# Graph network on one core: ScalarE's order in the sheaf pass, and the place of a node piece on TensorE

**Profiler page.** How to read it: one execution, slowest core, us unless ns; L and a number is a source line. 1 busy time by engine, 2 the same in 40 slices (tenths; PEclk the granted TensorE clock), 3 DMA queues, 4 the chain that set the end, 5 groups by cost and what they waited for, 6 DMA issues and landing times.

```text
span 11138.5 us, 126967 instructions
## 1 busy us (share of the span) xinstructions
PE 6088.4 (55%) x33212; PEld 5108.2 (46%) x33212; DVE 4531.9 (41%) x11012; ACT 2087.7 (19%) x5704; POOL 7871.8 (71%) x8331
## 2 busy tenths in 40 slices
PE   3555554545555555777777775344444445555555
PEld 3444444434444444666656664333333333333334
DVE  5444444313333334888888785122222222222222
ACT  1000000000000002666666663000000001111111
POOL 4777777677777775766666665777777767777775
PEclk8666666566666666877777776566565556556666
DMA  4111111112222221111111111111111111111111
GB/s 53 30 29 30 30 30 30 29 54 59 58 58 58 59 58 40 42 39 39 38 39 39 38 39 30 28 28 29 28 29 28 29 29 33 33 33 33 33 33 37
DMA packets 573210, 420.63 MB, mean 38 GB/s; under 512 B 399785, under 2 KB 439533, under 8 KB 572989
## 3 DMA queue, kind: packets, MB, share of 16 engines
q0 software_dynamic: 266240, 354.95, 13.9%
q1 hardware_dynamic: 293741, 60.29, 2.7%
q10 hardware_dynamic: 13008, 3.28, 0.2%
HBM read 386.36 MB, written 31.53 MB: 38 GB/s over the span
## 4 chain that ended last, share of the span: by engine, by line
POOL 54%; issue 27%; DVE 11%; PE 4%; ACT 2%; DVEq 2%; DMA 0%; POOLq 0%; ACTq 0%; SPq 0%
POOL ringS L807 28%; POOL dstI L807 14%; POOL srcI L807 13%; PE psA L1157 2%; DVE prod L1517 1%; DVE psB L1517 1%; DVE vecs L1517 1%; DVE vecA L1517 1%; DVEq L2106 1%; PE psB L1157 1%; DVE sc L1661 1%; DVE psA L1517 1%; DVE msg L1517 1%; PE psC L1157 1%; PE psD L1157 1%
## 5 line engine op out<-in xcount | busy, mean ns | idle before, releaser
L807 POOL DMA_INDIRECT ringS<-tab_h,ixS x3328 | 3142.5, 944 | 1241.6 <-issue 1019.7
L1157 PE MATMUL psA<-onehot,msg 128*64 128x128 f32 x6656 | 1435.0, 406 | 1148.9 <-DVE onehot L1517 822.3
L1517 DVE TENSOR_TENSOR acc<-acc,psA 64x128 f32 (+2 forms) x1040 | 293.8, 282 | 4237.4 <-PE psA L1157 4121.7
L1157 PE MATMUL psA<-onehot,ringS 128*65 128x128 f32 (+2 forms) x4992 | 1119.2, 416 | 1638.7 <-DMA ringS<-tab_h,ixS 905.9
L1157 PEld LDWEIGHTS psA<-onehot,msg 128*64 128x64 f32 x6656 | 1299.0, 218 | 1403.5 <-issue 1400.0
L807 POOL DMA_INDIRECT srcI<-tab_h,ixS x1664 | 1574.7, 946 | 507.1 <-issue 507.1
L807 POOL DMA_INDIRECT dstI<-tab_h,ixS x1664 | 1572.1, 945 | 507.1 <-issue 506.8
L1157 PEld LDWEIGHTS psA<-onehot,ringS 128*65 128x65 f32 (+2 forms) x4992 | 1028.4, 258 | 1707.1 <-issue 1706.9
L807 POOL DMA_INDIRECT ringS<-tab_sheaf,ixS x832 | 788.2, 947 | 490.8 <-issue 241.6
L1517 DVE TENSOR_TENSOR onehot<-psD,rel 128x1024 f32<-128x1024 f32 x832 | 1014.8, 1220 | 250.6 <-issue 250.6
L1157 PE MATMUL psA<-onehot,dstI 128*65 128x128 f32 (+2 forms) x2496 | 558.5, 416 | 788.3 <-DMA dstI<-tab_h,ixS 408.5
(11 more groups left out here) (249 smaller groups left out, 8200.6 us busy)
## 6 DMA issues: line engine op xcount, KB each, us to landing
ringS<-tab_h,ixS POOLq DMA_INDIRECT x3328
srcI<-tab_h,ixS POOLq DMA_INDIRECT x1664
dstI<-tab_h,ixS POOLq DMA_INDIRECT x1664
ringS<-tab_sheaf,ixS POOLq DMA_INDIRECT x832
attr<-in_edge_attr SPq DMA_DIRECT2D x207, 64.0 KB
srcI<-tab_sheaf,ixS POOLq DMA_INDIRECT x416
dstI<-tab_sheaf,ixS POOLq DMA_INDIRECT x416
tab_h<-srcI SPq DMA_DIRECT2D x25, 256.0 KB
```

The source lines that it names most:

```text
L807: pool.indirect_dma_start(slot, None, table[:, :], bass.IndirectOffsetOnAxis(ap=index, axis=0))\
L1157: return nc.tensor.matmul(out_, lhsT, rhs, start=start, stop=stop)
L1517: return v.tensor_tensor(out_, a, b, op)
```

**Old kernel.**

- time, median of 3: 11134.86 us (11132.19 to 11145.94)
- the profiled execution's own time: 11140.36 us
- its span: 11138.5 us
- mean granted TensorE clock: 0.656 of full speed

**Reference program.**

```python
def _householder(params):
    A = jnp.zeros(params.shape[:-1] + (D, D), params.dtype)
    A = A.at[..., TI, TJ].set(params) + jnp.eye(D, dtype=params.dtype)
    Q, R = jnp.linalg.qr(A)
    s = jnp.sign(jnp.diagonal(R, axis1=-2, axis2=-1))
    s = jnp.where(s == 0, jnp.ones_like(s), s)
    return Q * s[..., None, :]
...
    xi = xf[col]
    xj = xf[row]
    cat_ve = jnp.concatenate([xi, xj], axis=-1)
    cat_ue = jnp.concatenate([xj, xi], axis=-1)
    Fve = _householder(_mlp(cat_ve, mlp1_w, mlp1_b, mlp2_w, mlp2_b))
    Fue = _householder(_mlp(cat_ue, mlp1_w, mlp1_b, mlp2_w, mlp2_b))
    xjr = xj.reshape(-1, D, H)
    msg = jnp.einsum('eka,ekb,ebh->eah', Fve, Fue, xjr)
    msg = msg * (dis[col] * dis[row])[:, None, None]
    agg = jax.ops.segment_sum(msg.reshape(-1, D * H), col, num_segments=n)
```

**Change tried.** On ScalarE, the copies of the parameters of a group leave the head of the next step and stand in the step that made the group's hidden values, behind the last part of the one-hot and ahead of the root of the norms (`norms`) of the group before. The last part of the one-hot also goes ahead of that root. On VectorE, the first two products of the parameters go ahead of the reciprocal of the norms. On TensorE, the turning of a chunk's sums (`mix3`) moves from the end of the step with s = 3 to the end of the step with s = 4; its input is staged by ScalarE at the end of the step with s = 3, as before.

```diff
--- before.py
+++ after.py
@@ -1075,10 +1075,6 @@
                 ac = Chain(act, act_chain, start)
 
                 def step(hid, vec):
-                    if vec:
-
-                        held(act, act_turns, (sides_taken, vec.nth(NCH + 1)))
-                        parameters(vec.nth(NCH + 1), vec.h, parP, 2 * UT)
                     if hid:
 
                         n = hid.nth(NCH + 1)
@@ -1101,10 +1097,14 @@
                     if hid:
                         hidden(n)
                     if vec:
-                        norms(vec.nth(NCH + 1))
                         ac.wait()
                         nc.scalar.activation(onehot[h][:, :, :], onehot[h][:, :, :], ACT.Relu, bias=1.0,
                                              scale=-1.0).then_inc(onehot_ready[h], 1)
+                    if hid:
+                        held(act, act_turns, (sides_taken, hid.nth(NCH + 1)))
+                        parameters(n, hid.h, parP, 2 * UT)
+                    if vec:
+                        norms(vec.nth(NCH + 1))
 
                 def front(s, j):
                     if s == 3:
@@ -1485,7 +1485,7 @@
                     step(None, None, Group(0, NG - 1))
 
                 skewed_octets(pe, lambda e: step(e, e.before(1) if e.c else None, e.before(3) if e.c > 2 else None), trail,
-                              lambda s, j: mix3(j, B) if s == 3 else None,
+                              lambda s, j: mix3(j, B) if s == 4 else None,
                               lambda s, j: turn_h3(j, B) if s == 1 else None)
 
                 linear(LINEAR, C, {0: (mix4,), 2: (lambda j: turn_h4(j, B),)})
@@ -1682,18 +1682,18 @@
                     p, t = par[hv][:, 0:S, :], vecs[hv][:, 0:S, :, :]
                     q = p if raw is None else raw
                     base, other = t[:, :, 0:4:3, :], t[:, :, 4:6, :]
+                if vec:
+
+                    dve.wait_ge(par_copied, nv)
+                    tt(coefs[:, :, 0:2], q[:, :, 1:3], along(p[:, :, 5], 2, 2), ALU.mult)
+                    ch.add(tt(coefs[:, :, 2], q[:, :, 2], p[:, :, 0], ALU.mult))
+                    vs = ch.value()
                 if mes:
 
                     n, h, xs_, out_, done = mes
                     dve.wait_ge(norm_ready, n)
                     ch.add(v.reciprocal(inverse, sc[2][:, 0:S, :]))
                     ms = ch.value()
-                if vec:
-
-                    dve.wait_ge(par_copied, nv)
-                    tt(coefs[:, :, 0:2], q[:, :, 1:3], along(p[:, :, 5], 2, 2), ALU.mult)
-                    ch.add(tt(coefs[:, :, 2], q[:, :, 2], p[:, :, 0], ALU.mult))
-                    vs = ch.value()
                 if mes:
                     sides = vecs[h][:, 0:S, 0:D, :].rearrange("p (t s) v k -> p t s v k", s=2)
                     scales = inverse.rearrange("p (t s) v -> p t s v", s=2)
```

**Effect.** The edit saved 1.1% of the run time.

| | before | after |
|---|---|---|
| time, median | 11139.35 us (11132.19 to 11145.94, 4 runs) | 11014.67 us (11007.54 to 11016.98, 4 runs) |
| ratio, 95% interval | | 0.9887 (0.987 to 0.9904) |
| span of the profiled execution | 11138.5 us | 11010.9 us |
| mean granted TensorE clock | 0.656 | 0.662 |

The changed kernel is 124.7 us (1.1%) faster. First the page of after: total busy time, and slices, now of 275 us.

A forecast was written before the change was run, and what follows sets the result against it. With VectorE's wait for the copies opened, the chain through TensorE's sums (10.6 us) and VectorE's work (9.7 us) were to bound ordinary steps. Node sums 80 us plus other steps 57 us, about 137 us, gave 10995 us, between 10935 and 11070.

The forecast's parts named there:

- The turned sums: Sheaf pass, step with the node sums (13.84 us): one step later its input is long there; about 3.5 us, 23 times, 80 us.
- Four ordinary steps at 0.4 us each: Sheaf pass, four ordinary steps (10.33 us) in each eight: each gives back 0.4 to 0.5 us, not 1.2.
- the chain from a message through TensorE's sums to the root: Message, TensorE's sums, one-hot, perceptron, copies, root: roughly 10.6 us against VectorE's own 9.7 us; 10 us over alternating steps.
- closer steps would keep TensorE at the faster rate: TensorE, possible extra: sixteen products took 3.64 us after 1.13 us idle, 1.96 us without; no gain put on it.
- The other steps at 0.6 us an octet: Sheaf pass, the others of each eight steps: 0.6 us; with the ordinary ones 2.2 us, 26 times, 57 us.
- VectorE's waits at the loop's end and for the exponent would stay: VectorE in the sheaf pass: these two waits stay as before the change; no gain counted.
- The way to the other side: Root behind copies waiting for TensorE, 0.3 us longer each step, and moved turning delays perceptron as before: 11197 us; slower 0.03.

**Why the prediction was right in the sum and wrong in two of its steps.**

Below, interval s is the time from VectorE's reciprocal of the norms in the step with that s to the next one, as a mean over 22 octets with node pieces; an octet is the eight steps of one turn of the loop.

**The main cause.** Two things in ScalarE's and TensorE's orders held VectorE back, and the change took them out. The turning of the node sums stood ahead of the perceptron on TensorE and waited for a stage that ScalarE made only behind the root and the one-hot; with the turning alone moved one step later the kernel took 11070.9 us, 68.6 us less. The last part of the one-hot, 1.04 us, stood between the root of the norms and the copies of the parameters, and ahead of two node pieces that VectorE waits for, the exponent of a chunk and the root of the chunk's norm; with it moved as well, and nothing else, the kernel took 10965.8 us, a further 105.2 us less. Of these, 4.33 us an octet, 3.01 us came in intervals 5 to 7 and only 0.54 us in the four ordinary intervals 0 to 3. The remaining parts of the change, the early copies and VectorE's products ahead of the reciprocal, cost 48.9 us together, which leaves the 124.7 us measured.

**The forecast was 10995 us, between 10935 and 11070; measured were 11014.7 us.** The sum of 137 us was near, but partly by luck, because its errors cancelled. It had 80 us for the turned sums, 42 us for ordinary steps and 16 us for the others. By the intervals, the changed kernel gained 86 us in the first (3.75 us, 23 times) and 56 us in the last (2.42 us, 23 times), and lost 18 us in the ordinary steps (0.70 us, 26 times).

**The turned sums: right.** The forecast took 3.5 us in each of 23 octets, 80 us. The interval of that step fell from 13.65 to 9.90 us, 3.75 us or 86 us in 23 octets. The place alone gave 2.88 us of it, the one-hot most of the rest.

**Four ordinary steps at 0.4 us each: wrong, in size and sign.** The forecast saw that with VectorE's wait gone the chain from a message through TensorE's sums to the root would bind, put it at 10.6 us, and took 10 us as the mean step. The four intervals s = 0 to 3 took 40.99 us before and 41.69 us after. With only the turning and the one-hot moved they took 40.42 us, so even without the parts that cost time they gave back 0.57 us, and not 1.6 us. The mechanism was there, the chain was undersized. The chain that ended last, in one octet of after (start us, duration us):

```profile
5182.54 0.61 DVE rest L1517
...
5183.59 6.34 PE psA L1157 x32
...
5190.04 0.22 ACT nrel L1091
...
5190.59 0.84 ACT onehot L1094 x3
5191.47 1.26 ACT onehot L1094 x4
5192.73 0.28 ACT hreT L892
...
5193.14 1.02 PE psD L1157 x6
...
5194.55 0.30 ACT par L858
5194.87 0.19 DVE psB L1517
5195.06 0.57 DVE psB L1695
```

A message set is ready at 5183.2; its 32 products take 6.34 us, then come the first part of the one-hot, the perceptron's hidden values, its second layer on TensorE, the copies, and on VectorE the products and the reciprocal behind them. From the message to the end of the root, the links that the forecast named, it is 11.8 us (5183.15 to 5194.97) and not 10.6 us. The vectors are scaled at 5195.65, 12.5 us after the message, as VectorE's products and reciprocal come on top, which the forecast's chain did not have. The forecast did not say what it took for each link. That 32 products behind a wait can take 6.57 us stood in the trace of before (5262.37 to 5268.94); the second sixteen there:

```profile
5265.81 3.13 PE L1157 MATMUL psA<-onehot,rest 128*64 128x128 f32 x16
```

Every second step pays this chain: in this octet the starts of the reciprocals are 9.73, 11.82, 9.60 and 11.35 us apart. With half of TensorE's message sums left out these four intervals of the changed kernel fell to 9.70 to 9.80 us and the run to 10941.9 us; the kernel before didn't move when the same sums were left out (ratio 1.0001, 0.9992 to 1.0011). So TensorE's sums became a bound through the change.

**The 6.34 us and the clock.** The forecast hoped that closer steps would keep TensorE at the faster rate. The changed kernel in four stretches, with columns length, busy us of PE, PEld, DVE, ACT and POOL, granted clock, DMA share, GB/s:

```profile
5179.60:5183.50 3.90, 1.00 (x6) 0.81 (x6) 3.20 (x12) 2.71 (x10) 0.94 (x1) 0.83 0.16 32
5183.60:5187.00 3.40, 3.40 (x16) 3.40 (x17) 3.37 (x15) 1.59 (x3) 2.42 (x3) 0.50 0.12 27
5187.10:5189.90 2.80, 2.80 (x21) 2.63 (x23) 2.80 (x9) 0.00 (x0) 2.19 (x3) 0.66 0.16 37
5194.10:5197.70 3.60, 3.60 (x33) 3.44 (x32) 2.80 (x13) 3.49 (x11) 2.74 (x3) 1.00 0.22 48
```

In 5179.6 to 5183.5 TensorE was busy for 1.00 us of 3.90 us. The first products of the sums then ran at a granted clock of 0.50, which is 1.2 GHz, and the rest at a mean of 0.66; with the next sums right behind the perceptron the clock stood at 1.00, 2.4 GHz, and the 32 products took 3.71 us (5194.07 to 5197.78). The Trainium skill, "TensorE: Matmul & The Clock Gate", section "What's actually happening", gives these two levels, the lower one as that of an idle engine. The trace agrees: both levels are there, and the lower one came after TensorE had stood idle for most of 3.9 us. Over 4700 to 6500 us the mean granted clock rose from 0.78 to 0.80 only. The clock did not make the gain: between 4700 and 6700 us the first sixteen products of a group took 3.32 us in the mean before and 3.31 us after, the second sixteen 2.29 and 2.30 us.

**The other steps at 0.6 us an octet: too small.** The forecast held that VectorE's waits at the loop's end and for the exponent would stay. Intervals 5 to 7 fell by 2.42 us. With the turning alone they had not moved (12.42, 15.20, 13.60 us); with the one-hot ahead of the root as well they were 11.39, 14.11 and 12.71 us. The wait at the loop's end did stay, 2.6 us an octet before and after. The wait for the exponent did not: ScalarE makes it behind the root and, before, behind the one-hot too, and VectorE's wait for it fell from 50.4 to 33.4 us in 2000 us, 2.40 to 1.45 us an octet. The wait for the root of the chunk's norm, 16.1 us in 2000 us or 0.77 us an octet before, is gone, and so is the wait for the copies in interval 5, 0.74 us. The Trainium skill, "Perfetto Trace Analysis", section "Tensor Engine Instruction (MATMUL, LD_WEIGHTS)", says that ScalarE and VectorE take their instructions strictly in the order of their queues. The trace agrees: in all 208 groups of the kernel before ScalarE ran the root and then the 1.04 us one-hot, and no exponent, chunk's root or copy came between them.

**The way to the other side: half true.** The forecast named the risk that the root would wait behind copies that wait for TensorE, at 0.3 us a step. With VectorE's reciprocal first in both, the early copies made the kernel 27.1 us slower than copies at the head (10992.9 against 10965.8 us), 0.13 us a step. ScalarE's copies waited 47.7 us for TensorE in 174 steps of the changed kernel, 0.27 us each. The other half, that the moved turning would delay the perceptron as before, did not come: TensorE no longer waits for the stage. The rows of after show what the root now stands behind:

```profile
5192.90 1.04 ACT L1101 ACTIVATE onehot<-onehot 128x1024 f32<-128x1024 f32 x1
5194.18 0.37 ACT L858 ACTIVATE vecs<-psD 128x32 f32<-128x32 f32 x3 [0.24 <-PE psD L1157]
...
5194.54 0.30 ACT L858 ACTIVATE par<-psD 128x96 f32<-128x96 f32 x1
5194.67 0.30 ACT L907 ACTIVATE sc<-sc 128x64 f32<-128x64 f32 x1
```

The norm sum had been ready since 5192.24, but ScalarE was busy with hidden values and one-hot until 5193.94. The copies put the root off from there by 0.73 us, of which 0.24 us is the wait for TensorE.

**VectorE's order: left out of the sum.** The forecast gave it no price. The reciprocal takes long for its size, and the products are short. The first fence is the changed kernel, the second the one with turning and one-hot moved and the reciprocal first, each in a step without a wait:

```profile
5183.06 0.26 DVE L1517 TENSOR_TENSOR psB<-psD,par 128x32 f32<-128x32 f32 x2
5183.24 0.54 DVE L1695 RECIPROCAL psB<-sc 128x64 f32<-128x64 f32 x1
5183.82 0.29 DVE L1517 TENSOR_TENSOR psB<-vecs,psB 128x128 f32<-128x128 f32 x1
```

```profile
5187.77 0.54 DVE L1689 RECIPROCAL psB<-sc 128x64 f32<-128x64 f32 x1
5188.23 0.21 DVE L1517 TENSOR_TENSOR psB<-psD,par 128x32 f32<-128x32 f32 x2
5188.36 0.29 DVE L1517 TENSOR_TENSOR psB<-vecs,psB 128x128 f32<-128x128 f32 x1
```

With the products first, 0.76 us pass from their start to the scaling of the vectors, with the reciprocal first 0.59 us: the short products fit behind the long reciprocal, not the other way round. The changed kernel with the reciprocal first again, and nothing else undone, took 10992.9 us, 21.8 us less. The intervals of the two ratios, 0.987 to 0.9904 and 0.9852 to 0.9885, overlap, but the runs themselves don't (11007.5 to 11017.0 and 10991.4 to 10994.0 us), and the intervals 5 to 7 are 0.16 to 0.21 us shorter each. Where the copies stay behind the root the same order costs more: with turning and one-hot moved and the products first the kernel took 11049.1 us, 83.3 us more than with the reciprocal first, as VectorE must then wait for root and copies before its reciprocal. Beside products first the early copies save 34.4 us; they cost time only beside the reciprocal first. The Trainium skill, "VectorE: DVE Perf Modes", section "First, the fixed hardware budget", says that the reciprocal is an iterated divide with a repeat count of 8. The trace agrees in kind: 64 elements a partition took 0.54 us, and a product of 128 elements 0.28 us.

What stays open is how the 27.1 us of the early copies come about: with the reciprocal first in both, intervals 1 and 3 grew by 0.64 and 0.61 us through them, 2 and 4 shrank by 0.33 and 0.23 us, and no run took the copies' wait for TensorE away by itself. From the trace that wait is part of the cause; how large a part is not shown.

**What to carry to other kernels.**

In a skewed pipeline, look on each engine for what stands between the instruction that just became ready and the one that another engine waits for: here a 1.04 us one-hot that nobody needed for two steps cost 105 us, and a piece that waited in the wrong step 69 us. Look at the steps with special pieces too: over two thirds of the 105 us came in the last three steps of an octet. When such a wait is taken out, size the next chain with each link as it runs behind a wait (32 products took 6.34 us there and 3.71 us elsewhere), and up to the instruction that truly resumes. Put the parts of a change in one by one: two of the four here gave 174 us and the other two took 49 us back.

**What the runs showed of the hardware that was not expected.**

In the changed kernel, between 4700 and 6700 us, the first sixteen fp32 products of a group's sums took 3.13 to 3.65 us in all 128 groups in which they had waited for a message, 2.67 to 3.60 us in 15 with another idle time of 0.18 to 0.56 us in front, and 1.96 to 2.72 us in the 34 in which they stood right behind the perceptron. The wait right in front does not decide it alone: in the kernel before, in the same 2000 us, 38 groups without a wait took 1.93 to 3.68 us, and 122 that had waited for a message 1.93 to 3.65 us. Leaving out half of the products brought the granted clock from 0.80 to 0.65 in 4700 to 6500 us and still saved 72.8 us.
